# A fused four-layer kernel on eight cores: the loads of the mixing placed some groups later, and twelve spare matmuls at the head of the feed forward

## Chip, cores and metric

One Trainium2 chip, 8 cores. Each core computes two of the sixteen batch entries, alone: there is no traffic between cores. The metric is the device time in microseconds of the slowest core.

## The reference, cut to what matters

Four residual layers run over x (16 x 256 x 512, float32), each scaled by the tanh of a gain, each with a layer norm ahead of it:

```python
x = x + tanh(g_xattn[0]) * long_conv(ctx, ctx, layernorm(x), taps, D)   # mixing
x = x + tanh(g_ffn[0])   * moe(layernorm(x), router, shared, experts)   # top 2 of 8
x = x + tanh(g_xattn[1]) * cross_attention(layernorm(x), ctx, mask)     # 16 heads
x = x + tanh(g_ffn[1])   * grouped_ffn(layernorm(x), gate_up, down)     # 4 experts by row
```

The mixing has 32 heads of 8 channels. For each head all pairs of context channels are multiplied, convolved causally along 512 positions with the head's taps, and contracted with the normed x. The last layer, the feed forward, sends row r to expert r mod 4: gate and up product, silu, product, down product.

## The kernel before, in words

The program has the mixing (`mix_phase`), a barrier of all engines, the experts (`moe_phase`), the attention (`attention_phase`) and the feed forward (`ffn_phase`). Each engine has one instruction stream written out by hand; semaphores order them. Matmul operands are split into a high and a low part (`_hi`, `_lo`, float32r), so one product is three matmuls: the high part is made by a copy on ScalarE (or, for one expert, VectorE or GpSimd), the low part by a subtraction on VectorE or GpSimd.

**The mixing.** One step is a head h; four heads are a group g (QUAD is 4).
- SyncE loads the head's taps as a skewed matrix, 256 KB, into one of six slots (`skew`, L202); for h of 6 and above it first waits for the convolution h - 6. Between these it asks for three of the four pieces of the turned context (`context`, L189, 352 KB each) behind heads 2, 5 and 7. After head 31 it loads the mask twice (L217) and a bias, waits for the three low parts of the projection weights (`wlo_ok`, L219) and loads the second expert's gate and up weights (L220, 1.5 MB).
- ScalarE has a DMA queue of its own. It asks for the four pieces of the first (shared) expert's gate and up weights (L338, 384 KB each) and for the context rows of the two batch entries (L341, 512 KB each) ahead of the groups, and makes the pieces' high parts (L344) there too, each behind a wait for its piece. In the loop over groups (from L352) it makes the squares of group g + 2, waits for the fold of group g, copies the rest of it (the fold copy, L360, `oc_ok`); in groups 0 and 1 the high part of the context rows (L363); in group 3 it waits for the low parts of the expert pieces and asks for the projection weights (L357, 768 KB, into the raw tile of the expert's weights); in group 4 it makes their high part (L366).
- TensorE convolves head h (L388, four products of falling width), behind the taps, the pair products (`kv_ok`), the squares and `z_ok` of head h - 4. Behind head 20 it turns the first half of the rows back (L399); behind head 27 it turns two normed tiles (L409). After head 31 it waits for all low parts of context rows and weights (L424, L425), does four key projections of six matmuls each (L434), with the second turning back (L399) behind the first two.
- VectorE multiplies the convolution with the queries (L481 to L486, `z_ok`), behind the GpSimd sum of head h - 4; it reduces the sums of head h - 2 (L495), which for the first head of a group waits for the fold copy of the group two before, and folds each group (L501). Behind heads 10 to 13 it makes the low parts of the expert pieces (L531). Behind heads 21, 22 and 25 it adds rows, takes statistics and normalises.
- GpSimd adds the two halves of z (L284, the sum of head h) and behind the last head of group g makes the pair products of group g + 2 (L245, L247). `split(n)` (L255) makes low parts: n 0 and 1 of the mask rows, 2 to 5 of the context rows (L265), 6 to 8 of the projection weights (L268). `PIECES` (L141) lists behind which head each stands.

**The head of the feed forward.** Behind the last attention product TensorE turns the last group (`turn(GROUPS - 1)`, L1425), waits for VectorE's divided outputs and turns them back for four row groups (L1366). VectorE adds these to x, takes statistics and normalises row group by row group. TensorE then turns the normed rows (L1621), ScalarE makes their high part, VectorE their low part (L1718), and `gate(0)` follows (L1614 to L1616, 12 matmuls), then `turn(1)`, `up(0)`, and so on (L1663 to L1683).

## Time and profile before

| | us |
|---|---|
| runs: median of 3 | 431.31 |
| runs: lowest, highest | 412.88, 435.86 |
| profiled execution, own time | 410.13 |
| profiled execution, span of the slowest core | 408.3 |
| spans of all cores | 399.1 to 408.3 |

The span goes from the first to the last instruction of a core. All rows further down are of the slowest core of the profiled execution. A timeline row gives start and length of a run of like instructions; in brackets stands how long the engine was idle before it and which instruction, by the profile, released it. PE is TensorE, DVE is VectorE, ACT is ScalarE, POOL is GpSimd, SP is SyncE; a q behind the name is the engine's DMA queue.

### The profile page before, as it was taken

What the parts mean: (1) busy time and instruction counts of PE and PEld (TensorE: products, weight loads), DVE (VectorE), ACT (ScalarE), POOL (GpSimd) and SP (SyncE); (2) the same over time, 40 slices, a digit from 0 to 9 for tenths busy, and PEclk for the clock granted to TensorE, in tenths of its full rate; (3) what the DMA queues carried; (4) which work ended last, traced back from release to release, by engine and by line L of the source; (5) the groups of instructions that cost most, each with busy time, mean ns of one, the idle gap of its engine ahead of it and who ended that gap; (6) DMA issues with size and microseconds to landing.
All of it is one profiled execution on the core that took longest, in us unless ns stands there. A gap on an engine that the chain in (4) does not pass through costs nothing.

```text
span 408.3 us, 5312 instructions; the slowest of 8 cores (399.1 to 408.3 us)
## 1 busy us (share of the span) xinstructions
PE 361.3 (88%) x1696; PEld 259.4 (64%) x1696; DVE 259.8 (64%) x470; ACT 181.5 (44%) x322; POOL 174.7 (43%) x161
## 2 busy tenths in 40 slices
PE   0596979686999999999999799999999898869996
PEld 0495868575788888888888665445544443258784
DVE  3664879887723637074453779978777661587572
ACT  2262401035331443240340477876777575753470
POOL 4569699935701733031130374010440973353431
PEclk9997789898999999999999999999999998968999
DMA  6899996322675383620061364746457445182331
GB/s 153 179 213 248 245 247 138 88 120 79 199 271 176 80 224 109 214 96 1 2 173 53 121 168 137 227 116 178 125 139 168 138 108 190 34 303 87 132 141 53
DMA packets 25718, 59.95 MB, mean 147 GB/s; under 512 B 4701, under 2 KB 4957, under 8 KB 24919
## 3 DMA queue, kind: packets, MB, share of 16 engines
q1 hardware_dynamic: 23691, 54.66, 47.1%
q10 hardware_dynamic: 2000, 4.95, 4.0%
q8 instruction: 14, 0.23, 0.2%
q14 instruction: 13, 0.11, 0.1%
HBM read 50.23 MB, written 9.08 MB: 145 GB/s over the span
## 4 chain that ended last, share of the span: by engine, by line
PE 61%; DVE 6%; DMA 5%; ACT 1%; issue 1%; POOL 1%; ACTq 0%; DVEq 0%
PE att_psB L1381 7%; PE att_psS L1420 6%; PE att_psO L1340 5%; DMA att_qk<-att_mrow 5%; PE moe_psD L765 3%; PE moe_psD L764 3%; PE moe_psD L766 3%; PE moe_psU L764 3%; PE moe_psG L765 3%; PE moe_psG L764 3%; PE moe_psU L766 3%; PE moe_psU L765 3%; PE moe_psG L766 3%; DVE att_nmax L1454 2%; PE att_psS L1340 1%
## 5 line engine op out<-in xcount | busy, mean ns | idle before, releaser
L1454 DVE TENSOR_REDUCE att_nmax<-att_psS 128x1 f32<-128x512 f32 x128 | 79.6, 684 | 19.7 <-PE att_psS L1420 19.7
L1321 ACT ACTIVATE att_pt<-att_psB 128x512 f32<-128x512 f32 x128 | 69.2, 595 | 30.8 <-PE att_psB L1381 21.7
L388 PE MATMUL mix_psY<-mix_kv,mix_skew 128*128 128x288 f32 (+3 forms) x256 | 53.0, 371 | 11.5 <-DMA mix_skew<-taps_pad 4.3
L388 PEld LDWEIGHTS mix_psY<-mix_kv,mix_skew 128*128 128x128 f32 x256 | 47.0, 220 | 17.7 <-issue 6.3
L1420 PE MATMUL att_psS<-att_qk 128*128 128x512 f32 x128 | 55.6, 441 | 1.3 <-DVE att_nmax L1454 0.7
L1381 PE MATMUL att_psB<-att_qk 128*128 128x512 f32 x128 | 52.3, 418 | 4.1 <-DMA att_qk<-att_mrow 3.6
L666 POOL TENSOR_TENSOR moe_hid<-moe_hid,cwb 128x512 f32<-128x512 f32 x12 | 19.0, 1591 | 75.6 <-DVE moe_hid L892 54.2
L1420 PEld LDWEIGHTS att_psS<-att_qk 128*128 128x128 f32 x128 | 23.8, 187 | 32.5 <-DVE att_nmax L1454 27.2
L892 DVE TENSOR_TENSOR moe_hid<-moe_psU,moe_act_g 128x512 f32<-128x512 f32 x15 | 10.3, 690 | 50.1 <-issue 30.7
L284 POOL TENSOR_TENSOR mix_zs<-mix_z 128x352 f32<-128x352 f32 x32 | 30.6, 968 | 15.3 <-DVE mix_z L486 15.2
L722 ACT ACTIVATE moe_act_g<-moe_psG 128x512 f32<-128x512 f32 x15 | 8.9, 599 | 59.4 <-PE moe_psG L766 59.4
L1381 PEld LDWEIGHTS att_psB<-att_qk 128*128 128x128 f32 x128 | 24.0, 190 | 17.1 <-ACT att_pt L1321 8.6
L1340 PE MATMUL att_psO<-att_pt,att_va 128*32 128x512 f32 x224 | 29.6, 604 | 0.7 <-ACT att_pt L1321 0.5
L1541 POOL TENSOR_TENSOR ffn_dn_lo<-ffn_dn_raw,ffn_dn_hi 128x512 fp32r<-128x512 f32 x12 | 15.4, 1301 | 20.5 <-DVE ffn_xa L1714 7.8
L1227 POOL TENSOR_TENSOR att_yo<-att_osb,mbc 128x512 f32<-128x512 f32 x4 | 5.1, 1287 | 42.4 <-ACT att_osb L1280 25.0
L495 DVE TENSOR_REDUCE mix_psQ<-mix_zs 128x88 f32<-128x352 f32 x32 | 16.5, 518 | 7.0 <-POOL mix_zs L284 4.0
L481 DVE TENSOR_TENSOR mix_z<-mix_psY,mix_qq 128x256 f32<-128x256 f32 x32 | 13.3, 415 | 10.0 <-PE mix_psY L388 7.8
L765 PE MATMUL moe_psD<-moe_dn_lo,moe_h_hi 128*128 128x512 f32 x48 | 19.2, 399 | 0.0
L764 PE MATMUL moe_psD<-moe_dn_hi,moe_h_hi 128*128 128x512 f32 x48 | 18.9, 394 | 0.0
L766 PE MATMUL moe_psD<-moe_dn_hi,moe_h_lo 128*128 128x512 f32 x48 | 18.8, 392 | 0.0
L360 ACT ACTIVATE mix_oc<-mix_psQ 128x160 f32<-128x160 f32 x8 | 2.4, 301 | 34.6 <-DVE mix_oc L501 34.6
L1688 DVE TENSOR_TENSOR ffn_gu_lo<-ffn_gu_raw,ffn_gu_hi 128x1024 fp32r<-128x1024 f32 x12 | 14.9, 1277 | 0.4 <-ACT ffn_gu_hi L1556 0.3
(277 smaller groups left out, 821.2 us busy)
## 6 DMA issues: line engine op xcount, KB each, us to landing
mix_skew<-taps_pad SPq DMA_DIRECT2D x32, 256.0 KB, 6.3
att_qk<-att_lay SPq DMA_DIRECT2D x31, 208.0 KB
gu_raw<-in_moe_gu SPq DMA_DIRECT2D x4, 1536.0 KB, 7.4
ffn_gu_raw<-in_ffn_gu SPq DMA_DIRECT2D x16, 256.0 KB, 4.2
ffn_gu_raw<-in_ffn_gu SPq DMA_DIRECT2D x8, 512.0 KB, 5.6
moe_dn_raw<-in_moe_dn SPq DMA_DIRECT2D x5, 768.0 KB, 5.6
cwb<-cw_rows SPq DMA_DIRECT2D x12, 256.0 KB
att_lay<-moe_k_hi SPq DMA_DIRECT2D x8, 256.0 KB, 7.3
```

What stands on the lines that cost most here:

```text
L284: pool.tensor_tensor(zs[:, h % RING].rearrange("p l w s -> p l s w"), z[:, h % RING, :, 0:4, :], z[:, h % RING, :, 4:8, :], ALU.add).then_ ...
L388: mm = pe.matmul(psY[h % 4][:, lag * PAIRS:LB * PAIRS], skew[:, h % SKEWS, lag * P:(lag + 1) * P], kv[:, g % 2, h % QUAD, 0:LB - lag, :].r ...
L495: dve.tensor_reduce(o[g % 2][:, i], zs[:, h % RING], AX.X, ALU.add).then_inc(sum_ok, 1)
L666: pool.tensor_tensor(hid[:, j % 2, :], hid[:, j % 2, :], cwb[:, u % 2, c, :], ALU.mult).then_inc(hid2_ok, 1)
L764: pe.matmul(o, w_hi, x_hi, start=first, stop=False)
L765: pe.matmul(o, w_hi, x_lo, start=False, stop=False)
L766: return pe.matmul(o, w_lo, x_hi, start=False, stop=last)
L1321: act.activation(pt[:, e % PTS, k, j, :], psB[(8 * e + i) % 3][:], ACT.Exp).then_inc(exp_ok, 1)
L1340: mm = pe.matmul(psOut(g)[2 * HD * h:2 * HD * (h + 1), :], va[:, b, k, h0 + h, :], pt[:, (2 * g + h // 2) % PTS, k, h % 2, :], start=(k == ...
L1381: pe.matmul(psB[n % 3][:], room(e)[:, 1, j, k * P:(k + 1) * P], room(e)[:, 0, j, :], start=True, stop=True).then_inc(b_ok, 1)
L1420: pe.matmul(psS[n % 3][:], room(u)[:, 0, j, k * P:(k + 1) * P], room(u)[:, 1, j, :], start=True, stop=True).then_inc(s_ok, 1)
L1454: dve.tensor_reduce(nmax[:, u % 2, j, k:k + 1], psS[n % 3][:], AX.X, ALU.max, negate=True).then_inc(max_ok, 1)
```

## The change

In the mixing SyncE asks for the last two context pieces behind heads 8 and 14. ScalarE asks for the context rows in groups 1 and 2, for the projection weights in group 2, into a tile of their own (`w_raw`), and for the expert pieces in groups 3 and 4; the high parts follow in groups 3 (context rows), 4 (weights) and 4 and 5 (pieces). VectorE makes the pieces' low parts behind heads 23, 24, 27 and 28 (`LOWS`). GpSimd makes the context rows' low parts behind heads 18, 20, 21 and 22 and the weights' behind 25, 27 and 29. SyncE's load of the second expert's weights waits for the pieces' low parts and no longer for the weights'.

In the feed forward a function `spare` issues matmuls of 512 columns from expert 0's weights into a PSUM bank whose content is not read: three ahead of the turning back, six ahead of `turn(0)`, three behind it.

```diff
--- before.py
+++ after.py
@@ -138,7 +138,8 @@
     PADW = L + P
     SKEWS = 6
     HALF = MH // KC
-    PIECES = (6, 9, 11, 13, 15, 18, 21, 24, 26)
+    PIECES = (6, 9, 18, 20, 21, 22, 25, 27, 29)
+    LOWS = (23, 24, 27, 28)
     RING = 4
     LAG = 2
     SUMS = 4
@@ -149,7 +150,6 @@
     kraw = spare[:, 0:BC * KC]
     mk, neg = spare[0:BC, BC * KC, :], spare[0:BC, BC * KC + 1, :]
     mq, mkr = zhi[0:BC], zlo[0:BC]
-    w_raw = m["gu_raw"][:, 0:2].rearrange("p k f -> p (k f)").rearrange("p (w k c) -> p w k c", w=3, k=KC)
     with ExitStack() as ctx:
         sb = lambda n, sh, dt=F32: ctx.enter_context(nc.sbuf_tensor(f"mix_{n}", sh, dt))
         ps = lambda n: ctx.enter_context(nc.psum_tensor(f"mix_{n}", [P, 512], F32))
@@ -162,6 +162,7 @@
         qq = sb("qq", [P, LB, MH, 2 * PAIRW])
         z = sb("z", [P, RING, LB, 2 * SUMS, SLOTW]); zs = sb("zs", [P, RING, LB, SLOTW, SUMS])
         r_raw = sb("r_raw", [P, LB, NE])
+        w_raw = sb("w_raw", [P, 3, KC, C])
         oc = sb("oc", [P, LB, MH, PAIRW])
         taps_pad = nc.dram_tensor("taps_pad", (MH, PADW), F32, kind="Internal").ap()
         psY = [ps(f"psY{i}") for i in range(4)]
@@ -202,8 +203,8 @@
                 sp.dma_start(skew[:, h % SKEWS, :], bass.AP(tensor=taps_pad.tensor, offset=h * PADW, ap=[[1, P], [1, L]])
                              ).then_inc(skew_in[h % SKEWS], 16)
 
-                if h in (2, 5, 7):
-                    context(sp, {2: 1, 5: 2, 7: 3}[h])
+                if h in (2, 8, 14):
+                    context(sp, {2: 1, 8: 2, 14: 3}[h])
                 if h == 4:
                     sp.dma_start(mk, d["mask"]).then_inc(mk_in, 16)
                     sp.dma_start(r_raw[:], d["router"]).then_inc(r_in, 16)
@@ -216,7 +217,7 @@
             for b in range(BC):
                 sp.dma_start(m["mbc"][:, b, :], d["mask"][b:b + 1, :].broadcast_to((P, L))).then_inc(s["mb_in"], 16)
             sp.dma_start(m["bqk"][:], d["b_qk"]).then_inc(s["bqk_in"], 16)
-            sp.wait_ge(s["wlo_ok"], 3)
+            sp.wait_ge(s["gulo_ok"], LB)
             sp.dma_start(m["gu_raw"][:], d["moe_gu"][1]).then_inc(s["gu_in"], 16)
 
         @block.gpsimd
@@ -334,12 +335,14 @@
             act.wait_ge(neg_ok, 1)
             for r in (0, 2):
                 act.activation(mkr[:, r, :], neg, ACT.Copy).then_inc(mhi_ok, 1)
-            for k in range(LB):
+            squares(3)
+
+            def gate_load(k):
+
                 act.dma_start(m["gu_raw"][:, k, :], d["moe_gu"][0][:, k, :]).then_inc(gu0_in[k], 16)
-            squares(3)
-            for b in range(BC):
-                act.dma_start(cr[:, b], d["ctx_rows"][:, b]).then_inc(cr_in[b], 16)
-            for k in range(LB):
+
+            def gate_high(k):
+
                 act.wait_ge(gu0_in[k], 16)
                 act.activation(m["gu_hi"][:, k, :], m["gu_raw"][:, k, :], ACT.Copy).then_inc(s["guhi_ok"], 1)
 
@@ -352,18 +355,27 @@
             for g in range(MH // QUAD):
                 if 2 <= g < MH // QUAD - 2:
                     squares(g + 2)
-                if g == 3:
-                    act.wait_ge(s["gulo_ok"], LB)
-                    act.dma_start(w_raw, d["w_qkv"]).then_inc(w_in, 16)
                 act.wait_ge(fold_ok, g + 1)
                 heads = slice(QUAD * g, QUAD * (g + 1))
                 act.activation(oc[:, :, heads, WRAP * BC:].rearrange("p l h w -> p h l w"), o[g % 2][:, :, :, WRAP * BC:PAIRW], ACT.Copy).then_inc(oc_ok, 1)
-                if g < BC:
-                    act.wait_ge(cr_in[g], 16)
-                    act.activation(cr_hi[:, g], cr[:, g], ACT.Copy).then_inc(chi_ok, 1)
+                if g in (1, 2):
+                    act.dma_start(cr[:, g - 1], d["ctx_rows"][:, g - 1]).then_inc(cr_in[g - 1], 16)
+                if g == 2:
+                    act.dma_start(w_raw[:], d["w_qkv"]).then_inc(w_in, 16)
+                if g == 3:
+                    gate_load(0)
+                    gate_load(1)
+                    for b in range(BC):
+                        act.wait_ge(cr_in[b], 16)
+                        act.activation(cr_hi[:, b], cr[:, b], ACT.Copy).then_inc(chi_ok, 1)
                 if g == 4:
+                    gate_load(2)
+                    gate_load(3)
                     act.wait_ge(w_in, 16)
-                    act.activation(w_hi[:], w_raw, ACT.Copy).then_inc(whi_ok, 1)
+                    act.activation(w_hi[:], w_raw[:], ACT.Copy).then_inc(whi_ok, 1)
+                if g in (4, 5):
+                    gate_high(2 * g - 8)
+                    gate_high(2 * g - 7)
                 if g == 6:
                     act.wait_ge(s["mrow_out"], 16 * 2)
                     turned(0)
@@ -525,8 +537,8 @@
                 gate(h)
                 if h >= LAG:
                     sums(h - LAG)
-                if 10 <= h < 10 + LB:
-                    k = h - 10
+                if h in LOWS:
+                    k = LOWS.index(h)
                     dve.wait_ge(s["guhi_ok"], k + 1)
                     dve.tensor_tensor(m["gu_lo"][:, k, :], m["gu_raw"][:, k, :], m["gu_hi"][:, k, :], ALU.subtract).then_inc(s["gulo_ok"], 1)
                 if h == HALF:
@@ -1423,6 +1435,7 @@
                     exponents(n - BEHIND)
             outputs(GROUPS - 1, LB - 1)
             turn(GROUPS - 1)
+            ffn["spare"](pe, 3)
             pe.wait_ge(yT0_ok, 1)
             pe.wait_ge(yT_ok, LB * (GROUPS - BY_DMA))
             for e in range(FE):
@@ -1660,7 +1673,9 @@
                 mm.then_inc(down_ok, 1)
 
 
+        spare(pe, 6)
         turn(0)
+        spare(pe, 3)
         gate(0)
         turn(1)
         up(0)
@@ -1682,6 +1697,12 @@
         down(2, (2, 3))
         down(3)
 
+    def spare(pe, count):
+        pe.wait_ge(guhi_ok, LB)
+        weights = part("gu_hi", 0)
+        for n in range(count):
+            pe.matmul(psT[1][:], weights[:, n % LB, 0:P], weights[:, n % LB, 0:FI], start=True, stop=True)
+
     def gate_low(dve, e, ks):
         for k in ks:
             dve.wait_ge(guhi_ok, LB * e + k + 1)
@@ -1772,7 +1793,7 @@
         add(3)
 
     return {"sync": sync, "table": table, "gpsimd": gpsimd, "scalar": scalar, "tensor": tensor,
-            "second_gates": second_gates, "vector": vector}
+            "second_gates": second_gates, "spare": spare, "vector": vector}
 
 
 def kernel(**inputs):
```

## Rows read from the trace of the kernel before

**Rows 1.** the page, its first line

```profile
span 408.3 us, 5312 instructions; the slowest of 8 cores (399.1 to 408.3 us)
```

**Rows 2.** windows: us, busy by engine, granted clock (1 is 2.4 GHz), DMA share, GB/s

```profile
10.00:33.00 23.00, 18.63 (x96) 16.60 (x96) 16.18 (x45) 8.88 (x16) 14.18 (x17) 1.00 0.91 188
33.00:62.00 29.00, 22.50 (x99) 19.77 (x100) 19.55 (x55) 7.40 (x13) 24.38 (x24) 0.77 0.92 251
62.00:86.00 24.00, 19.49 (x105) 17.19 (x104) 21.49 (x61) 3.57 (x7) 21.37 (x22) 0.92 0.51 146
```

**Rows 3.** timeline of PE, mixing: start us, us, what, count [idle before <-releaser]

```profile
23.61 9.35 PE L388 MATMUL mix_psY<-mix_kv,mix_skew 128*128 128x288 f32 x56
35.94 2.83 PE L388 MATMUL mix_psY<-mix_kv,mix_skew 128*128 128x288 f32 x8 [2.98 <-POOL mix_kv L245]
```

**Rows 4.** timeline of ACT, mixing

```profile
26.33 0.35 ACTq L338 DMA_DIRECT2D gu_raw<-in_moe_gu  x1
...
30.36 1.86 ACTq L341 DMA_DIRECT2D cwb<-in_ctx_rows  x2
...
41.40 0.84 ACT L344 ACTIVATE gu_hi<-gu_raw 128x768 fp32r<-128x768 f32 x1 [1.97 <-DMA gu_raw<-in_moe_gu]
```

**Rows 5.** DMA issues: out<-in, queue, count, KB each, median us to landing

```profile
mix_skew<-taps_pad SPq DMA_DIRECT2D x32, 256.0 KB, 6.3
...
gu_raw<-in_moe_gu ACTq DMA_DIRECT2D x4, 384.0 KB, 10.8
...
cwb<-in_ctx_rows ACTq DMA_DIRECT2D x2, 512.0 KB, 14.3
```

**Rows 6.** groups of DVE, 40 to 60 us: count | busy us, mean ns | idle before

```profile
L495 DVE TENSOR_REDUCE mix_psQ<-mix_zs 128x88 f32<-128x352 f32 x9 | 4.7, 520 | 5.4 <-ACT mix_oc L360 2.9 <-POOL mix_zs L284 2.4
L531 DVE TENSOR_TENSOR gu_lo<-gu_raw,gu_hi 128x768 fp32r<-128x768 f32 x4 | 4.5, 1132 | 0.0
```

**Rows 7.** groups of POOL, 33.3 to 61.6 us

```profile
L284 POOL TENSOR_TENSOR mix_zs<-mix_z 128x352 f32<-128x352 f32 x12 | 11.8, 998 | 4.6 <-DVE mix_z L486 4.6
L245 POOL TENSOR_TENSOR mix_kv<-mix_cT 128x768 f32<-128x768 f32 x3 | 5.3, 1777 | 0.0
L265 POOL TENSOR_TENSOR cr_lo<-cwb,cr_hi 128x512 fp32r<-128x512 f32 x3 | 3.8, 1268 | 0.0
L247 POOL TENSOR_TENSOR mix_kv<-mix_cT 128x128 f32<-128x128 f32 x3 | 2.1, 711 | 0.0
```

**Rows 8.** windows, head of the feed forward

```profile
363.00:371.00 8.00, 6.59 (x22) 5.02 (x21) 6.32 (x12) 2.86 (x4) 3.22 (x4) 0.58 0.38 158
```

**Rows 9.** chain that ended last, feed forward: start us, us, what

```profile
366.36 0.43 PE ffn_psG L1616
...
370.94 0.23 PE ffn_psU L1615
```

**Rows 10.** groups of POOL, 61.6 to 86 us

```profile
L284 POOL TENSOR_TENSOR mix_zs<-mix_z 128x352 f32<-128x352 f32 x14 | 13.3, 953 | 2.5 <-DVE mix_z L486 2.5
...
L245 POOL TENSOR_TENSOR mix_kv<-mix_cT 128x768 f32<-128x768 f32 x2 | 3.1, 1528 | 0.0
...
L247 POOL TENSOR_TENSOR mix_kv<-mix_cT 128x128 f32<-128x128 f32 x2 | 0.9, 467 | 0.0
```

**Rows 11.** timeline of PE, end of the mixing

```profile
87.22 1.23 PE L399 MATMUL mix_psQ<-ident,mix_oc 128*128 128x128 f32 x8 [0.49 <-ACT mix_oc L360]
```

**Rows 12.** timeline of PE, head of the feed forward

```profile
358.60 0.72 PE L1366 MATMUL att_psB<-ident,att_yT 128*128 128x128 f32 x4 [1.34 <-DVE att_yT L1464]
...
362.61 1.11 PE L1621 MATMUL ffn_psT<-ident,ffn_xa 128*128 128x128 f32 x4 [0.94 <-DVE ffn_xa L1714]
365.14 0.80 PE L1614 MATMUL ffn_psG<-ffn_gu_hi,ffn_zhi 128*128 128x512 f32 x1 [1.41 <-DVE ffn_zlo L1718]
...
370.11 0.60 PE L1621 MATMUL ffn_psT<-ident,ffn_xa 128*128 128x128 f32 x4
```

**Rows 13.** timeline of DVE, head of the feed forward

```profile
371.38 0.69 DVE L1718 TENSOR_TENSOR ffn_zlo<-ffn_psT,ffn_zhi 128x512 fp32r<-128x512 f32 x1 [1.72 <-ACT ffn_zhi L1585]
```


## Prediction

> **What bounds the kernel now.** I read the page first: the slowest core takes 408.3 us, the others 399.1 and more [rows 1]. The profiled execution's own time is 410.13 us, so 1.8 us lie around the span, and nothing in the change touches them. Then I cut the head of the program, the mixing, into three stretches of time [rows 2]. Up to 33 us TensorE runs head after head, seven in 9.35 us, 1.34 us each [rows 3]. From 33 to 62 us no compute engine is full, but the DMA engines have a share of 0.92 at 251 GB/s, and TensorE's granted clock is 0.77, a mean of its two levels (1.2 and 2.4 GHz) [rows 2]. From 62 to 86 us VectorE is busy 21.49 and GpSimd 21.37 of 24 us and the DMA share is 0.51: there these two, which hand each head to one another, are the bound [rows 2].
>
> Why the middle is slow shows in a few rows. TensorE stands still for 2.98 us before the head at 35.94 [rows 3]. The row names a product of GpSimd for it; that had been done for long by the program's order, so I take it for the skewed taps of this head. ScalarE's fold copies stand in its queue behind four waits for the first expert's pieces, the last until 41.40 [rows 4]. A piece takes 10.8 us to land and the context rows behind them 14.3, where one head's taps take 6.3 [rows 5]. VectorE waits 2.9 us for a fold copy [rows 6], and GpSimd, fed by VectorE, is idle for 4.6 us [rows 7].
>
> Last comes the head of the feed forward. From 363 to 371 us the granted clock is 0.58 [rows 8]; matmuls start 0.43 us apart there and 0.23 soon after [rows 9].
>
> **The mixing, part by part.** No work goes; it moves. I add up GpSimd's queue, since every head passes through it.
>
> First part, from head 7's sum at 33.3 us to head 18's, which ended at 61.6. Gone are 4.6 us of idle time, as ScalarE no longer waits for pieces ahead of its first fold copies. Gone are three low parts of the context rows (they stood behind heads 11, 13, 15 and 18 and now 18, 20, 21, 22): 3 x 1.268 = 3.8 us. Gone is a stretching: the same products took 1.777 and 0.711 us here and 1.528 and 0.467 in the last stretch, the sums 0.998 and 0.953: 3 x 0.249 + 3 x 0.244 + 12 x 0.045 = 2.0 us [rows 7, 10]. I put it down to VectorE's low parts of the pieces, which stood behind heads 10 to 13 and took 1.13 us each, 4.5 in all [rows 6]. Together 10.4 us: head 18 would be through at 51.2.
>
> Second part, from there to head 31's sum. Back come the 3.8 us of low parts and, as VectorE's four now stand behind heads 23, 24, 27 and 28, the 2.0 us of stretching. GpSimd's 2.5 us of waits there [rows 10] can stay or vanish. So the mixing ends 10.4 - 5.8 = 4.6 us earlier, up to 7.1. VectorE's own sum allows it: 21.49 + 4.5 = 26.0 us, against GpSimd's 21.37 + 5.8 = 27.2.
>
> Can DMA feed this? Between 33.3 and 51.2 us the new order asks for eleven heads' taps (2.9 MB), one context piece (0.36), the context rows (1.05), the weights (0.79) and two pieces of the expert (0.79): 5.9 MB. At full share, 251 / 0.92 = 273 GB/s [rows 2], that is 21.6 us, for a stretch of 17.9. The taps and the context piece alone need 12; the rest has slack, its first users standing in groups 3, 4 and 5. But both queues feed the same engines. The rows show the split: 4 x 384 and 2 x 512 KB, 2.6 MB on ScalarE's queue, were asked for from 26.33 us on, the last two at 30.36 and about a microsecond later, which landed about 14 us after [rows 4, 5]: 2.6 MB in 19 us, 137 GB/s, half. At half, a head of taps (262 KB) comes every 262 / 137 = 1.9 us, while GpSimd could do one in 0.95 + (1.53 + 0.47) / 4 = 1.45 [rows 10]. A queue of 2.6 MB, full for 19 us, lets taps fall 19 x (1 - 1.45 / 1.9) = 4.5 us behind; the lead of six slots (6 x 1.45 = 8.7 us less the 6.3 of landing) takes up 2.4. So taps cost 0 to 2.1 us if the lead is whole, 4.5 if it is not. I take 1.3, nearer to the first, as the loads come in four portions with gaps between. The Trainium skill (DMA: Bandwidth & Descriptors, Queues, rings and completion order) says that a DMA engine takes turns between the queues that have work for it. By that rule, the trace agrees, and the moved loads slow the taps wherever they stand.
>
> At the end of the mixing something new is late. The last low part of the projection weights moves from behind head 26 to behind head 29, and TensorE's key projections wait for it. Before, nothing held them, and the transposes behind waited only 0.49 us for ScalarE [rows 11]. In the new order the first two of them (12 matmuls by 0.23, 2.8 us) run beside GpSimd's last two sums and VectorE's fold. I charge 0.3 us. If the clock falls in that wait, 12 x 0.20 = 2.4 us come on top. The second expert's load now waits for VectorE's low part at head 28; it is used only behind the barrier, after the whole tail of the mixing: nothing. ScalarE issues its loads between fold copies, each of which has a whole group to spare, and it makes the high parts there: nothing. The two context pieces moved from heads 5 and 7 to 8 and 14 are used from heads 16 and 24 on: nothing. The weights' own tile costs room only.
>
> Mixing: midway of 4.6 and 7.1 is 5.9; less 1.3 and 0.3, **4.3 us**. Ends: 7.1 and 4.6 - 4.5 - 2.4 = -2.3 (slower).
>
> **The spare products.** Twelve, 0.23 us each at the upper level and 0.43 at the lower [rows 9]. Three go where TensorE waited 1.34 us ahead of its transposes back: 0.7 or 1.3, hidden. Six go where it waited 0.94 us ahead of the first turn: 1.4, so 0.5 late, or 2.6, so 1.7 late. Three go into the 1.41 us ahead of the first gate: hidden [rows 12]. If the clock holds, that gate takes 12 x 0.23 = 2.8 us in place of 370.11 - 365.14 = 5.0 [rows 12]: 2.2 gained. VectorE's next low part waited 1.72 us behind it and had work up to there [rows 13], so 1.7 is what is handed on; the 0.5 goes against the first turn, which took 1.11 us at the lower level and would take about half. I take **1.7 us**, with ends -1.7 and +2.2. That the clock holds is likely: the waits in front of the fall (1.34, 0.94, 1.41) are all but filled. The Trainium skill (TensorE: Matmul & The Clock Gate, Part 4: PE-mode transpose) holds that transposes do not count as work for the clock. By that rule, the trace agrees (the level falls through a row of them), and it is the plain products that must hold it.
>
> Sum: 410.13 - 4.3 - 1.7 = 404.1 us, 1.5% less. The runs shown are 412.88, 431.31 and 435.86 us; the profiled execution is below all three and 21.2 us below their median. The sum stands for an execution like the profiled one, and a median of runs may lie above it by as much.
>
> **Rivals.** A: the middle frees wholly, no taps are late and GpSimd's waits vanish: 7.1 + 1.7 = 8.8 us, 401.3. For it speaks that the idle time of ScalarE, VectorE and GpSimd there has one cause; against it 5.9 MB in 17.9 us.
>
> B: DMA stays the bound. Total bytes are the same, and the taps are late in the middle: 4.6 - 2.1 - 0.3 = 2.2, with the 1.7 of the spare products 3.9; with taps late by 4.5 it is 1.5: 406 to 409, say 407.5. For: a share of 0.92. Against: the wide slack of the moved loads.
>
> C: slower, because the last stretch, where GpSimd and VectorE are full, gets 5.8 us more while the first gains little. Taps late by 4.5 leave 10.4 - 4.5 = 5.9; against it stand 5.8, then 2.4 for key projections at the lower level and 1.7 for spare products that come late: 4.0 us slower, 414.1. It decides from taps over 3 us late together with a fallen clock at either place.
>
> D: the products do not hold the clock: 410.13 - 4.3 + 0 to 1.7, 405.8 to 407.5.
>
> **How the numbers follow.** Forecast 0.42 (own range 401.5 to 406.5), A 0.22, B 0.16, D 0.10, C 0.10. About 2% (8.2 us) is what can be told from no change. Faster by more: A and the forecast's lower edge, where several terms end well, 0.35. Slower by more: C with something on top, 0.07. Within: 0.58. The range starts at 399.5, the best end 410.13 - 7.1 - 2.2 = 400.8 and a little. Its upper end takes in C and a median that stands to the sum as that of the runs shown does, 404.1 + 21.2 = 425.3, and B beside it: 428.
>
> **What would show it.** Right: GpSimd idle for under 2 us between 33 and 60, head 18's sum through near 51, no wait of ScalarE for pieces, the last low part of the weights ending TensorE's last wait in the mixing, the first gate at 0.23 us a matmul. Wrong: TensorE waiting for taps by over 2 us between heads 14 and 26, a mixing that ends less than 2 us earlier, or the first gate still at 0.43.

## The result, and the profile after

The changed kernel takes 407.61 us (median of 22 runs, 404.85 to 426.63), the kernel before 431.07 (22 runs, 410.16 to 445.17). In most runs of the kernel before and in four of the changed one's, one half of the chip or more took longer at a lower granted clock, whatever the kernel; the medians hold these runs, while the comparison and the means below leave them out. The ratio is 0.9871, with a 95% interval of 0.9842 to 0.99: 1.3% less, 5.3 us, over four times the half width of the interval from no change. The sum had said 6.0 us less. The profiled execution has an own time of 407.6 us; its slowest core is again core 6.

The page of the changed kernel, its first line:

```profile
span 405.9 us, 5336 instructions; the slowest of 8 cores (396.9 to 405.9 us)
```

Windows of the changed kernel (columns as in [rows 2]):

```profile
10.00:33.00 23.00, 19.15 (x107) 17.19 (x106) 17.27 (x49) 9.08 (x17) 15.62 (x19) 1.00 0.88 192
33.00:62.00 29.00, 24.01 (x135) 21.47 (x133) 23.26 (x70) 7.62 (x13) 27.24 (x29) 0.94 1.01 259
62.00:86.00 24.00, 18.86 (x80) 15.40 (x80) 22.19 (x51) 5.56 (x11) 17.27 (x16) 0.79 0.46 133
```

In the middle stretch GpSimd goes from 19.55 to 27.24 us busy, nearly full, and TensorE's clock from 0.77 to 0.94 [rows 2]. The DMA engines are no less loaded: 259 GB/s in place of 251. More work fits beside the same traffic.

Groups of GpSimd in the changed kernel, 33.3 to 51 us, then 51 to 80.3 us, the end of head 31's sum (count | busy us, mean ns | idle before them):

```profile
L285 POOL TENSOR_TENSOR mix_zs<-mix_z 128x352 f32<-128x352 f32 x11 | 10.1, 931 | 1.5 <-DVE mix_z L498 1.5
L246 POOL TENSOR_TENSOR mix_kv<-mix_cT 128x768 f32<-128x768 f32 x3 | 4.6, 1530 | 0.0
L248 POOL TENSOR_TENSOR mix_kv<-mix_cT 128x128 f32<-128x128 f32 x3 | 1.4, 462 | 0.0
...
L285 POOL TENSOR_TENSOR mix_zs<-mix_z 128x352 f32<-128x352 f32 x14 | 14.0, 1009 | 2.2 <-DVE mix_z L498 2.2
L266 POOL TENSOR_TENSOR cr_lo<-cwb,cr_hi 128x512 fp32r<-128x512 f32 x4 | 5.1, 1287 | 0.3 <-ACT cr_hi L370 0.3
L269 POOL TENSOR_TENSOR w_lo<-mix_w_raw,w_hi 128x512 fp32r<-128x512 f32 x3 | 4.7, 1564 | 0.0
```

The first stretch has lost its low parts and its stretching, down to the predicted durations (1530 and 462 ns), and 3.1 of 4.6 us of idle time [rows 7]. In the second the low parts are back, the sums are up from 953 to 1009 ns [rows 10] and the weights' low parts take 1564 ns, where they took 1328. Head 18's sum ended at 51.0 us and head 31's at 80.3, where before it was 61.6 and 85.9.

Timeline of TensorE in the changed kernel, mixing (start us, us, what, count [idle before <-releaser]):

```profile
38.96 1.51 PE L400 MATMUL mix_psY<-mix_kv,mix_skew 128*128 128x288 f32 x8 [0.19 <-DMA mix_skew<-taps_pad]
42.97 8.36 PE L400 MATMUL mix_psY<-mix_kv,mix_skew 128*128 128x288 f32 x40 [2.51 <-DMA mix_skew<-taps_pad]
...
58.39 2.83 PE L400 MATMUL mix_psY<-mix_kv,mix_skew 128*128 128x288 f32 x16 [0.85 <-DMA mix_skew<-taps_pad]
63.19 2.78 PE L400 MATMUL mix_psY<-mix_kv,mix_skew 128*128 128x288 f32 x8 [1.98 <-DMA mix_skew<-taps_pad]
...
78.58 0.47 PE L446 MATMUL mix_psY<-cr_hi,w_hi 128*128 128x512 f32 x1 [1.51 <-issue]
```

Taps are still late in places: 3.55 us between heads 14 and 26 (the first three waits), 1.98 at head 27. The key projections now wait 1.51 us. The row names no releaser; the program has them behind the last low part of the weights, which GpSimd ended at 78.5.

Timeline of ScalarE in the changed kernel:

```profile
33.60 0.33 ACTq L362 DMA_DIRECT2D cwb<-in_ctx_rows  x1
...
40.59 0.34 ACTq L362 DMA_DIRECT2D cwb<-in_ctx_rows  x1
...
49.31 0.82 ACTq L342 DMA_DIRECT2D gu_raw<-in_moe_gu  x2
...
55.30 0.84 ACTq L342 DMA_DIRECT2D gu_raw<-in_moe_gu  x2
```

These requests turn out to matter most. The pieces, asked for at 26 us before [rows 4], are now asked for at 49 and 55.

Timeline of TensorE in the changed kernel, head of the feed forward:

```profile
356.32 0.93 PE L1704 MATMUL ffn_psT<-ffn_gu_hi 128*128 128x512 f32 x3
357.90 0.72 PE L1378 MATMUL att_psB<-ident,att_yT 128*128 128x128 f32 x4 [0.65 <-DVE att_yT L1477]
...
359.81 1.64 PE L1704 MATMUL ffn_psT<-ffn_gu_hi 128*128 128x512 f32 x6
361.92 0.66 PE L1634 MATMUL ffn_psT<-ident,ffn_xa 128*128 128x128 f32 x4 [0.46 <-DVE ffn_xa L1735]
362.33 0.94 PE L1704 MATMUL ffn_psT<-ffn_gu_hi 128*128 128x512 f32 x3
364.37 0.51 PE L1627 MATMUL ffn_psG<-ffn_gu_hi,ffn_zhi 128*128 128x512 f32 x1 [1.10 <-DVE ffn_zlo L1739]
...
367.28 0.60 PE L1634 MATMUL ffn_psT<-ident,ffn_xa 128*128 128x128 f32 x4
```

The spare products take 0.93 us for three: they run at the upper level. So does the first gate, 367.28 - 364.37 = 2.91 us in place of 4.97 [rows 12]. The six were not late: TensorE still waited 0.46 us behind them.

One number went the other way. In the attention, which the change does not touch, TensorE's waits for a 4 KB transfer of row maxima grew on this core. Waits of TensorE, 200 us on, in the kernel before and then in the changed one (us in total, times, longest):

```profile
PE att_psB L1381 <- DMA att_qk<-att_mrow: 3.6, 4, 1.6
```

```profile
PE att_psB L1393 <- DMA att_qk<-att_mrow: 7.1, 5, 2.5
```

### The profile page after: what moved, and what is told of

Same layout as the page of the kernel before. It is cut to its first block, busy times and chain, and to the rows that moved or that the text cites. A ratio compares the mean times of both kernels' runs of the same rounds, so it can differ in the third digit from the quotient of the medians.

```text
span 405.9 us, 5336 instructions; the slowest of 8 cores (396.9 to 405.9 us)
## 1 busy us (share of the span) xinstructions
PE 359.1 (88%) x1708; PEld 256.7 (63%) x1708; DVE 261.4 (64%) x470; ACT 181.7 (45%) x322; POOL 174.4 (43%) x161
## 3 DMA queue, kind: packets, MB, share of 16 engines
q1 hardware_dynamic: 23691, 54.66, 49.5%
## 4 chain that ended last, share of the span: by engine, by line
PE 61%; DMA 7%; DVE 5%; issue 2%; ACT 1%; POOL 0%; SPq 0%; ACTq 0%; DVEq 0%
DMA att_qk<-att_mrow 7%; PE att_psB L1393 6%; PE att_psS L1432 6%; PE att_psO L1352 4%; PE moe_psD L776 4%; PE moe_psD L777 4%; PE moe_psD L778 4%; PE moe_psG L776 3%; PE moe_psU L776 3%; PE moe_psU L778 3%; PE moe_psG L777 3%; PE moe_psG L778 3%; PE moe_psU L777 3%; DVE att_nmax L1467 2%; PE att_psS L1352 1%
## 5 line engine op out<-in xcount | busy, mean ns | idle before, releaser
L1467 DVE TENSOR_REDUCE att_nmax<-att_psS 128x1 f32<-128x512 f32 x128 | 79.8, 683 | 21.9 <-PE att_psS L1432 21.9
L400 PE MATMUL mix_psY<-mix_kv,mix_skew 128*128 128x288 f32 (+3 forms) x256 | 50.1, 358 | 10.0 <-DMA mix_skew<-taps_pad 9.4
L400 PEld LDWEIGHTS mix_psY<-mix_kv,mix_skew 128*128 128x128 f32 x256 | 44.6, 212 | 15.7 <-issue 6.0
L1239 POOL TENSOR_TENSOR att_yo<-att_osb,mbc 128x512 f32<-128x512 f32 x4 | 5.1, 1280 | 44.3 <-ACT att_osb L1292 26.1
L1554 POOL TENSOR_TENSOR ffn_dn_lo<-ffn_dn_raw,ffn_dn_hi 128x512 fp32r<-128x512 f32 x12 | 15.4, 1300 | 18.8 <-ACT ffn_dn_hi L1582 6.4
L712 ACT ACTIVATE moe_h_hi<-moe_hid 128x512 fp32r<-128x512 f32 x15 | 9.4, 625 | 13.4 <-POOL moe_hid L678 11.1
```

The source lines that it names most:

```text
L400: mm = pe.matmul(psY[h % 4][:, lag * PAIRS:LB * PAIRS], skew[:, h % SKEWS, lag * P:(lag + 1) * P], kv[:, g % 2, h % QUAD, 0:LB - lag, :].r ...
L1467: dve.tensor_reduce(nmax[:, u % 2, j, k:k + 1], psS[n % 3][:], AX.X, ALU.max, negate=True).then_inc(max_ok, 1)
```

## The experiments

Twelve runs: ten kernels, and the kernel before (e4) and the changed one (e8) once more. One execution's slowest core is a poor ruler here, so I cut every profiled execution into parts, core by core, and took means over the eight cores. "h14" is the end of GpSimd's sum of head 14; "mixing" is the start of the first expert product, behind the barrier; "middle" goes from there to the last attention product of line 1393 (1381 before), "last" from there to the end of the core; "gate" is the first gate. "Span" is the mean span of a core over all runs, not only the profiled one, with the count of core spans. e4 and e8 give middle, last and gate from four cores each.

| | h14 | h18 | h24 | h31 | mixing | middle | last | gate | span |
|---|---|---|---|---|---|---|---|---|---|
| before | 52.4 | 59.1 | 72.3 | 83.5 | 93.8 | 255.1 | 54.6 | 4.9 | 406.0 (324) |
| before again, e4 | 53.2 | 59.9 | 73.1 | 84.4 | 94.9 | 256.9 | 54.8 | 4.9 | |
| e2 spares only | 53.9 | 60.6 | 73.8 | 85.5 | 95.9 | 257.4 | 53.1 | 3.1 | 405.4 (32) |
| changed | 44.3 | 50.9 | 67.7 | 79.8 | 90.4 | 257.7 | 53.2 | 3.1 | 400.8 (160) |
| changed again, e8 | 44.4 | 50.6 | 67.2 | 79.6 | 90.9 | 257.8 | 53.1 | 2.9 | |
| e1 mixing only | 44.3 | 51.1 | 68.5 | 80.7 | 91.4 | 256.9 | 54.9 | 5.0 | 403.3 (40) |
| e3 all early | 49.5 | 55.9 | 72.2 | 84.6 | 95.4 | 256.2 | 53.1 | 2.9 | 404.9 (48) |
| e7 pieces early | 49.8 | 55.9 | 73.0 | 85.3 | 96.3 | 256.4 | 53.0 | 2.9 | 405.2 (68) |
| e12 rows early | 46.9 | 52.6 | 69.7 | 81.8 | 92.4 | 257.0 | 53.1 | 2.9 | 401.4 (24) |
| e6 weights earlier | 44.1 | 50.3 | 67.8 | 80.6 | 91.2 | 255.2 | 53.0 | 2.9 | 400.8 (80) |
| e5 maxima by ScalarE | 44.7 | 52.0 | 69.7 | 81.8 | 92.3 | 259.5 | 53.1 | 3.1 | 403.7 (72) |
| e10 without the six | 43.9 | 50.6 | 67.9 | 79.9 | 90.6 | 256.4 | 54.0 | 4.1 | 401.8 (32) |
| e11 all later | 43.8 | 49.6 | 65.9 | 80.5 | 91.1 | 257.8 | 53.2 | 3.1 | 401.6 (48) |
| e15 later, no wait | 44.1 | 49.9 | 64.5 | 80.4 | 90.9 | 256.1 | 53.0 | 2.9 | 401.0 (44) |

Executions of one kernel, or of kernels with the same mixing, differ in these means by up to 2 us at the end of the mixing (93.8 to 95.9, 90.4 to 92.3), by up to 1.6 at heads 14 and 18, and by up to 2.7 in the middle, which no kernel but e5 touches; single cores of one execution differ by 4 to 10 us in the mixing.

**e1, the mixing's part alone.**

```diff
-            ffn["spare"](pe, 3)
...
-        spare(pe, 6)
...
-        spare(pe, 3)
```

> The changed kernel without its twelve spare products (the rest of the change stays). Theory (the two parts add up, and each acts only in its place): the mixing ends 3 to 4 us earlier than before as a mean over the cores (93.8 us before, 90.4 in the changed kernel), the first gate of the feed forward takes 4.3 to 5.3 us again, and the time is 3.5 us below the kernel before, a ratio of 0.990 to 0.993. Rival 1 (what the mixing gains is given back in the attention, because the cores' 4 KB transfers of row maxima now take longer): the experts and the attention take 2 to 3 us more than the 255 us of before as a mean over the cores, TensorE's waits for the row maxima sum to 3.5 us or more, and the ratio is 0.996 to 1.001. Rival 2 (that longer middle was chance of one execution): middle near 255 us here.

The four runs that can be compared took 409.16 to 412.6 us; no ratio is on record, so the expected one was not tested. The mean spans give the mixing's part 2.7 us (406.0 to 403.3) and the spare products 2.5 (to 400.8). The mixing ends at 91.4, as in the changed kernel within the scatter, and the gate is back at 5.0: each part acts in its place. The middle is 256.9, between the theories.

**e2, the spare products alone** (the same calls and `spare`, in the kernel before).

> The kernel before with the twelve spare products and nothing else of the change. Theory: the first gate takes 2.8 to 3.0 us and not 4.3 to 5.3, DVE's wait behind it goes, and the time is 1.7 us below the kernel before, a ratio of 0.995 to 0.997; the mixing ends as before, near 94 us as a mean over the cores. Rival (the products hold the clock only in the changed kernel, or the six come late by as much as the gate gains): ratio 0.999 to 1.001.

The gate took 2.91 us in seven cores and 4.45 in one, and the last stretch went from 54.6 and 54.8 to 53.1: 1.6 us, in the other kernel as well. Only two runs can be compared (412.32 and 415.96 us), so the expected ratio was not tested; the mean span of a core is down by 0.6 us only, over 32 cores, and the mixing of the profiled execution ended late, at 95.9.

**e3, the loads early, all else as changed.**

```diff
+            for k in range(LB):
+                act.dma_start(m["gu_raw"][:, k, :], d["moe_gu"][0][:, k, :]).then_inc(gu0_in[k], 16)
             squares(3)
+            for b in range(BC):
+                act.dma_start(cr[:, b], d["ctx_rows"][:, b]).then_inc(cr_in[b], 16)
...
-                if g in (1, 2):
-                    act.dma_start(cr[:, g - 1], d["ctx_rows"][:, g - 1]).then_inc(cr_in[g - 1], 16)
...
-                    gate_load(0)
-                    gate_load(1)
...
-                    gate_load(2)
-                    gate_load(3)
```

> The changed kernel, but ScalarE asks for the four expert pieces and the context rows ahead of the groups, as in the kernel before; their high and low parts stay late, where the changed kernel has them, so no engine waits for these loads. Theory A (what the middle of the mixing lost before was ScalarE standing behind waits for pieces, with VectorE's and GpSimd's low parts in the way): head 18's sum ends within 1.5 us of the changed kernel's 51.0, the mixing ends within 1 us of it, and the time is within 0.2% of the changed kernel (ratio to the kernel before near 0.987). Theory B (what it lost was the DMA engines serving 2.6 MB beside the taps in 26 to 45 us): TensorE waits 2 us or more for taps between 30 and 45 us, head 18's sum ends 2 to 5 us later than 51.0, and half of that or more is left at the end of the mixing; ratio 0.991 to 0.997.

This decides the cause. Up to head 14, 3.7 us of the gain over e4 are there, from the low parts that stand later. The other 5.2 are not, though ScalarE waits for no load at all. Waits of ScalarE in e3, slowest core (5), 24 to 52 us:

```profile
ACT mix_kv L307 <- PE mix_psY L394: 11.0, 3, 6.2
ACT mix_oc L360 <- DVE mix_oc L507: 7.4, 2, 5.1
ACT mix_oc L360 <- issue: 1.9, 1, 1.9
```

Timeline of TensorE in e3, same core:

```profile
36.14 5.82 PE L394 MATMUL mix_psY<-mix_kv,mix_skew 128*128 128x288 f32 x24 [4.21 <-DMA mix_skew<-taps_pad]
```

ScalarE stands behind TensorE and VectorE, and TensorE behind the taps. The same shows in all cores: TensorE's waits for taps from 20 to 52 us are 4.5 us as a mean over the cores (0.9 in the changed kernel), and GpSimd's idle time between the sums of heads 7 and 18 is 5.8 us, where it was 4.0 and 3.9 in the two executions of the kernel before and is 1.0 in the changed one. In the mixing nothing of the gain is left at the end: 95.4 us, as before. Theory B held for the places in the trace, with a loss at its upper edge (4.9 us at head 18, 4.3 at the end of the mixing); no ratio is on record for e3. Its mean span, 404.9, lies 1.1 us below the kernel before's, and the spare products are in it.

**e4, the kernel before again; e8, the changed kernel again.**

> The kernel before once more, for its profile. Theory C (the change makes the cores' row maxima transfers slower): the mean over the cores of the experts and attention together is 254 to 256 us again and TensorE's waits for row maxima sum to 1 to 3 us a core. Theory N (these waits scatter from execution to execution whatever the kernel): the mean is 257 us or more, or single cores have waits of 4 us and more.

> The changed kernel once more, for its profile. Theory: the parts that the change touches repeat (mixing 90.4 us within 1 us as a mean over the cores, from the last attention product to the end 53.0 to 53.4 us), and the middle, which it does not touch, comes out anywhere between 255 and 258 us. Rival (the change makes the attention 2 to 3 us longer): 257.5 us or more again.

Kernel before again, middle 256.9; changed kernel again, 257.8. With e1 (256.9), e2 (257.4) and e3 (256.2) beside them, the 2.6 us by which the changed kernel's middle was longer are mostly the luck of the kernel before, whose 255.1 is the lowest of 14. e8's 257.8 alone would fit its rival too; e6 and e15, with 255.2 and 256.1, don't. e4 alone lies between its theories (256.9 us, up to 4.2 us of waits for row maxima on a core). Over the 96 cores of the table without e5, a core's middle rises by 1.2 us for each microsecond of these waits (correlation 0.82).

**e5, the row maxima sent by ScalarE.** `maxima_in` is called behind `maxima(u)` on ScalarE and no longer on SyncE.

> The changed kernel, but the 4 KB transfer of row maxima of each unit of the attention is issued by ScalarE right behind the maxima, and no longer by SyncE behind its other loads. Five profiled executions so far, of four kernels and of the kernel before twice, gave 255.1 to 257.7 us for experts and attention together as a mean over the cores, with TensorE's waits for row maxima at 0.5 to 7.1 us a core. Theory (the waits are the time the transfer stands in SyncE's queue behind loads): they fall to under 1 us a core, the middle to 253 to 254.5 us, and the time is 2 to 3 us below the changed kernel, a ratio to the kernel before of 0.980 to 0.983. Rival (they are the landing time of a small transfer beside the weights' traffic, whichever queue asks): waits of 2 us and more stay, and the ratio is 0.986 to 0.989.

Neither. The waits vanished (0.3 us over all eight cores) and the middle became 259.5, the longest of all. Timeline of ScalarE in e5, core 5:

```profile
250.53 0.25 ACT L1280 ACTIVATE att_mrow<-att_psM 8x128 fp32r<-8x128 f32 x1
250.81 0.63 ACTq L1082 DMA_DIRECT2D att_qk<-att_mrow  x1
251.48 4.04 ACT L1331 ACTIVATE att_pt<-att_psB 128x512 f32<-128x512 f32 x8 [0.70 <-PE att_psB L1391]
```

The issue takes 0.63 us of ScalarE, 16 times, ahead of the exponents for which TensorE waits (its weight loads 15.4 us on this core, 7.7 in the changed kernel): 10 us of ScalarE's time to save 2 to 4. The runs gave a ratio of 0.9934 (0.9883 to 0.9984).

**e6, the weights' low parts earlier.**

```diff
-    PIECES = (6, 9, 18, 20, 21, 22, 25, 27, 29)
+    PIECES = (6, 9, 18, 20, 21, 22, 24, 26, 27)
```

> The changed kernel with the three low parts of the projection weights behind heads 24, 26 and 27 in place of 25, 27 and 29. Theory (the last of them holds TensorE's key projections): TensorE's wait of 1.3 to 2.0 us ahead of the first key projection goes, and the mixing ends 0.5 to 1.0 us earlier, 89.4 to 89.9 us as a mean over the cores where the changed kernel has 90.4 and the one without spare products 91.4. Rival (GpSimd's queue is full up to head 31 and each microsecond of work ahead of it only moves that end): the wait goes or shrinks, but the last sum ends as late or later and the mixing ends at 90.4 to 91.4 us.

The rival. The wait ahead of the key projections went, head 31's sum ended at 80.6, and TensorE waited 0.8 to 3.4 us for ScalarE's last fold copy instead. Ratio 0.9867 (0.9811 to 0.9922), that of the changed kernel.

**e7 and e12, one load early each.** e7 is e3 with the context rows back in groups 1 and 2; e12 is the changed kernel with the rows asked for ahead of the groups.

> The changed kernel, but the four expert pieces (1.57 MB) are asked for ahead of the groups, as in the kernel before; the context rows (1.05 MB) stay in groups 1 and 2, where the changed kernel has them. With both early, head 14's sum ended at 49.4 us as a mean over the cores and the mixing at 95.4; with both late 44.3 and 90.4. Theory (each byte that the DMA engines carry beside the taps between 25 and 45 us makes the taps late by its own time): 1.57 of 2.62 MB gives 60% of the loss, head 14's sum at 47 to 48 us and a mixing that ends at 93 to 94. Rival (only the last to come, the context rows behind the pieces, hit the taps while their lead is used up): head 14's sum within 1 us of 44.3 and the mixing within 1 us of 90.4. Second rival (the first 1.57 MB alone do it): 49 us and 95.

> The changed kernel, but the context rows (1.05 MB) are asked for ahead of the groups and the expert pieces stay late: the counterpart of e7. Head 14's sum ended at 44.3 us as a mean over the cores with both late, at 49.8 with the pieces early and at 49.4 with both early. Theory (what counts is the bytes that the DMA engines carry ahead of head 14's taps; the rows are asked for at 34 to 41 us in the changed kernel, ahead of them in any case, the pieces at 49 and 55, behind them): head 14's sum within 1 us of 44.3, the mixing ends within 1 us of 90.7. Rival (any load that runs beside the taps before 33 us makes them late): 2 to 3 us later at both.

The pieces alone cost all that both cost: head 14 at 49.8, mixing at 96.3, ratio 0.9975 (0.9898 to 1.0052). The profiled execution of e7, 414.98 us, is a long one of its kernel (408.26 at best), so the mean spans are the safer ruler: over the changed kernel's 400.8 the pieces cost 4.4 us, both loads 4.1, the rows 0.6. The rows alone cost 2.6 us at head 14, more than "ahead of them in any case" allows, and 1.3 at the end of the mixing, which is within the scatter; e12 has no ratio on record. So 5.5 and 2.6 us do not add up to the 5.2 of both. What is shown is that the pieces are the larger part and that a load's moment counts besides its bytes; a rule for how much is not.

**e10, without the six.**

> The changed kernel with the three spare products ahead of the turning back and the three ahead of the first gate, without the six ahead of the first turn. Theory (the clock stays high only if all the waits there are filled): the first gate takes 4.3 us or more again in most cores, and the stretch from the last attention product to the end is 54 to 55 us where the changed kernel has 53.0 to 53.2. Rival (the three right ahead of the gate hold it alone): gate 2.9 us, stretch 52.5 to 53.2 us, as the six also cost up to 0.5 us.

The first gate took 2.92, 3.50, 2.91, 3.49, 5.29, 5.29, 5.28 and 4.37 us in cores 0 to 7. Timeline of TensorE in e10, core 6:

```profile
360.14 0.66 PE L1634 MATMUL ffn_psT<-ident,ffn_xa 128*128 128x128 f32 x4 [1.85 <-DVE ffn_xa L1734]
360.55 1.22 PE L1703 MATMUL ffn_psT<-ffn_gu_hi 128*128 128x512 f32 x3
362.60 0.79 PE L1627 MATMUL ffn_psG<-ffn_gu_hi,ffn_zhi 128*128 128x512 f32 x1 [0.83 <-DVE ffn_zlo L1738]
```

Core 2 has the same wait of 1.85 us, and its gate ran at the upper level. With the hole open the level falls in some cores and at another point of the gate in others; with the six in it, the gate took 2.9 us in 76 of the 80 cores of ten executions. So neither side held whole: the gate takes 4.3 us or more in four cores of eight, and the last stretch is 54.0 us; the six themselves cost nothing to be seen. The mean span, 401.8, is 1.0 us above the changed kernel's; the ratio, 0.9891 (0.9715 to 1.0068), from two runs, decides nothing.

**e11 and e15, everything later still.** e11 asks for rows and weights in group 3 and for all pieces in group 4.

```diff
-    PIECES = (6, 9, 18, 20, 21, 22, 25, 27, 29)
-    LOWS = (23, 24, 27, 28)
+    PIECES = (6, 9, 21, 22, 23, 24, 26, 27, 28)
+    LOWS = (25, 26, 27, 28)
```

e15 is e11 with (6, 9, 22, 23, 24, 25, 26, 27, 28) and (27, 28, 29, 30).

> The changed kernel with the moved loads a step later still: context rows and projection weights asked for in group 3 (about 49 us), all four expert pieces in group 4 (55 us), high and low parts behind them (context rows' low parts behind heads 21 to 24, weights' behind 26 to 28, pieces' behind 25 to 28). Theory (bytes ahead of the taps): 1.84 MB less ahead of head 14 to 18, so TensorE's waits for taps before 50 us go (2.7 us in the profiled execution of the changed kernel), head 18's sum ends 0.5 to 2 us earlier and as much is kept at the end of the mixing: 89 to 90 us as a mean over the cores, time 0.5 to 1.5 us below the changed kernel, ratio 0.983 to 0.986. Rival (GpSimd's own work sets the pace from head 10 on, and more of it is now crowded ahead of head 31): mixing at 90.5 to 92 us, ratio 0.987 to 0.991.

> As e11 (rows and weights asked for in group 3, pieces in group 4), but VectorE's low parts of the pieces behind heads 27 to 30 and not 25 to 28, and GpSimd's of the context rows behind 22 to 25 and not 21 to 24. In e11 head 24's sum ended at 65.9 us as a mean over the cores, 1.6 us ahead of the changed kernel's 67.5, but VectorE then waited up to 5.5 us for ScalarE's high part of the first piece, GpSimd 5.1 us behind VectorE, and head 31's sum ended at 80.5 where the changed kernel has 79.7. Theory (that wait was the whole loss; asking later for the loads gains in itself): it goes, head 24's sum ends at 65 to 66 us again and head 31's at 77.5 to 79, the mixing ends 1 to 2 us ahead of the changed kernel's 91.1 (the mean over five executions of kernels with its mixing), and the time is 1 us or more below it: ratio 0.980 to 0.985. Rival (the work of VectorE and GpSimd up to head 31 is the bound, and where it stands in that stretch is no matter): head 31's sum at 79.5 to 80.5 us, mixing at 90.5 to 91.5, ratio 0.986 to 0.989.

In e11 head 18's sum ended 1.2 us earlier and head 24's 1.6, and head 31's at 80.5 all the same. Timeline of VectorE in e11, core 3:

```profile
68.42 1.21 DVE L540 TENSOR_TENSOR gu_lo<-gu_raw,gu_hi 128x768 fp32r<-128x768 f32 x1 [5.45 <-ACT gu_hi L347]
```

I took that wait (1.1 to 5.5 us, by core) for the loss; e15 removed it, and its expectation fell too. Head 24's sum ended at 64.5, 3 us ahead, and head 31's at 80.4. One wait grew: in every core of e15 TensorE stands 2.8 to 5.6 us for the taps of head 27. On its slowest core (6):

```profile
66.89 2.83 PE L397 MATMUL mix_psY<-mix_kv,mix_skew 128*128 128x288 f32 x8 [4.65 <-DMA mix_skew<-taps_pad]
```

GpSimd, meanwhile, does not run dry. Groups of VectorE, then of GpSimd in e15, 60 to 80 us:

```profile
L540 DVE TENSOR_TENSOR gu_lo<-gu_raw,gu_hi 128x768 fp32r<-128x768 f32 x4 | 6.1, 1527 | 0.0
...
L285 POOL TENSOR_TENSOR mix_zs<-mix_z 128x352 f32<-128x352 f32 x8 | 9.9, 1237 | 0.8 <-DVE mix_z L495 0.8
```

GpSimd is idle 0.8 us of 20, and 0.4 us between the sums of heads 24 and 31 as a mean over the cores; its sums take 1237 ns there against 953 [rows 10], beside VectorE's four low parts. So the late taps cost little here: the work of the two engines is the bound, wherever it stands. The ratio of 0.9824 (0.9789 to 0.9859), which the theory had forecast, looks better than the changed kernel's, but it was taken against longer runs of the kernel before (413.77 us and up); its five compared runs have a median of 407.35 us, the changed kernel's eighteen one of 407.4. It beats the kernel before and is not shown to beat the changed one. e11's ratio was 0.988 (0.9806 to 0.9953).

## Why the prediction was wrong, and which of its steps held

**What failed: the last step, from microseconds to chances.** The sum took 6.0 us off, and its parts came out near. But I put 0.58 on "within 2%" as if 2% were what this kernel's measurement can tell; no row says so, and the runs told 1.3% with an interval of 0.3% to either side. A forecast of 1.5% less, with an own range that ended short of the old time, was a forecast of faster. A second step had the wrong cause: the prediction gave GpSimd's 4.6 us of idle time to ScalarE standing behind the pieces, and the runs showed the pieces' traffic in its place (below).

**The time.** 404.1 forecast, 407.61 measured: outside the own range (401.5 to 406.5) and inside rival B's (406 to 409). That does not speak for B, which had 1.5 to 3.9 us of gain. Of the 3.5 us, 0.7 are the sum; the rest is the base. The profiled execution of before had the shortest middle of 14 executions, and its 410.13 us lies below all 22 runs. That the new median stands near the sum, and not 21 us above it as the prediction allowed, is luck and says nothing of the change. Adding the parts up core by core over the table gives the change as mixing 94.9 to 91.1 (means of the three executions with the old mixing and of the five with the new: changed, e8, e1, e5, e10), last stretch 54.8 to 53.1, middle unchanged: 3.8 + 1.7 = 5.5 us, against 5.3 measured and 5.2 in the mean spans of a core. The mis-sized term of the sum is the mixing's: 4.3 forecast, 3.8 measured.

**First part of the mixing: size right, cause wrong.** On core 6, 10.6 us against 10.4; as a mean 59.9 to 51.0, 8.9, against 10.4 less the 1.3 for late taps. I gave 4.6 us to ScalarE no longer standing behind the pieces. The trace of before shows two waits ahead of GpSimd's long one on core 6, and [rows 6] has only the second:

```profile
38.80 0.42 DVE L481 TENSOR_TENSOR mix_z<-mix_psY,mix_qq 128x256 f32<-128x256 f32 x1 [3.59 <-PE mix_psY L388]
```

```profile
42.53 0.53 DVE L495 TENSOR_REDUCE mix_psQ<-mix_zs 128x88 f32<-128x352 f32 x1 [2.91 <-ACT mix_oc L360]
```

The first is TensorE's stand of 2.98 us, which the prediction read as late taps [rows 3] and then gave no share. e3 takes ScalarE's standing away and keeps the loads early, and gets nothing for it: from e4 to e3 head 18 gains 4.0 us, less than the 5.8 of low parts and stretching that went, and GpSimd's idle time grows from 3.9 to 5.8 us. From e3 to the changed kernel it gains 5.0, from the traffic alone. So the traffic is enough for the whole stall. Whether ScalarE's standing would be enough without it, no run tried. My own question "can DMA feed this?" asked about the new order, where the pieces hardly stand in the stretch; it should have asked what the old order paid. Rival B (the time goes to DMA, whose bytes stay) had the right resource and the wrong conclusion: the bytes stay, but moved behind head 18's taps they are carried while GpSimd, not DMA, sets the pace.

**Second part: right in size.** Predicted 5.8 us back, less up to 2.5 of waits, midway 4.5. Measured 5.0 on core 6, 4.7 as a mean (24.6 from head 18 to 31 before, 29.3 after). On core 6 the waits stayed at 2.5 (2.2 and 0.3); as a mean over the cores GpSimd's idle time there fell from 2.7 us (2.8 in e4) to 1.1 (1.2 in e8), so the work that came back is about 6.3, near the 5.8: four low parts at 1.29 us where one stood, and the stretching. It is what bounds e6, e11 and e15.

**Late taps: 1.3 predicted.** Waits of 2.7 us up to 51 us left GpSimd 1.5 us idle on core 6, and 1.0 as a mean over the cores. Near. In e3 and e7 the taps are late by more as soon as the other queue has loads out (4.5 and 3.9 us of TensorE's waits from 20 to 52 us, 0.9 in the changed kernel). The prediction's rule from the Trainium skill (DMA: Bandwidth & Descriptors, Queues, rings and completion order) fits that.

**Key projections: 0.3 predicted.** The wait was 1.3 to 2.0 us, but from head 31's sum to the end of the mixing the means give 10.4 us before and 10.8 after. Removing the wait (e6) gained nothing.

**Spare products: 1.7 predicted, 1.6 to 1.7 measured**, by e1 against the changed kernel and e2 against before. The gate is 2.91 us where I had 2.8. Rival D fell, and e10 shows that the six are needed to hold the level in nearly all cores. The six were not 0.5 us late either, as TensorE still waited 0.46 behind them. Rival C fell as well.

**The middle** was not in the prediction at all. Over the slowest core it took 4.9 us more than before and ate most of the gain of this core; repeats show it as scatter of the 4 KB transfers' waits (0.4 to 7.1 us a core), not as an effect.

**The signs.** Most of those named for "right" came: head 18's sum at 51.0, no wait of ScalarE for pieces, the last wait behind the weights' low part, the gate at 0.24 us a matmul. GpSimd's idle time from 33 to 60 us was 27.00 less 25.24, 1.8 us. But one sign of "wrong" came too: TensorE waited 3.55 us for taps between heads 14 and 26 on core 6, and over 2 us in seven of the eight cores, and the mixing gained all the same. The sign was badly chosen: TensorE does not set the pace there, so only what reaches GpSimd counts.

## What to carry to other kernels

Where a stall has both an engine waiting for a load and that load's traffic beside what feeds the bound engine, one experiment parts them: ask for the load early, use it late. Here the stall stayed whole with the traffic alone, and moving the requests gave 5.0 of the 8.9 us at head 18; the pieces' first request moved by 23 us. Once the next bound is two engines' own work, placing it better gives nothing (three kernels, within 1 us); I expect that only less work would, which no run tried. Compare a sum with means over all cores and repeated executions: the slowest core of one execution was off by more than half of this effect. And ask what a measurement can tell before putting chances on "no change".

## What the runs showed of the hardware that I had not expected

Of two neighbouring cores one moves less, as if they shared something of the DMA path. Windows of the kernel before, cores 4 and 5 (columns as in [rows 2]):

```profile
10.00:33.00 23.00, 18.86 (x96) 16.84 (x96) 16.19 (x45) 8.88 (x16) 14.19 (x17) 1.00 0.92 186
```

```profile
10.00:33.00 23.00, 19.84 (x103) 17.59 (x102) 16.96 (x50) 10.59 (x18) 17.50 (x21) 1.00 0.98 264
```

At about the same busy share of the DMA engines, core 4 moved 186 GB/s and core 5 264. All four pairs of the kernel before had such a loser, whose mixing ended 3.2 to 6.4 us later than its neighbour's (core 4 at 96.8, core 5 at 91.4). So a busy share of DMA engines says little of what they move, and the slowest core of this execution, core 6, is the loser of its pair. In the changed kernel the difference over these 23 us is smaller (185 to 217 GB/s over the eight cores). What the two share was not tried. The Trainium skill (HBM Reference, Specifications (TRN2)) says that the two cores of a domain share its bandwidth; that would allow such a pair, but no run here stopped one core to see the other.

Elementwise work of GpSimd and VectorE side by side goes with longer instructions on both: VectorE's low part of a piece took 1132 ns before [rows 6] and 1527 in e15, GpSimd's sum 931 ns in the stretch without low parts and 1237 beside them. The Trainium skill (GPSIMD Engine Reference, Specifications) has the two engines share an interface to the SBUF, with contention where VectorE's instruction has two inputs there, as a low part has; these numbers agree. One DMA issue costs ScalarE 0.63 us (e5), which is no small price for 4 KB.
